# The first FFN stage with its convolution out of step: pieces over all channels, a ring of product halves, the spectrum at the batch boundary

**Trace summary.** One profiled execution on the slowest core, in us unless ns is written; L12 is line 12 of the kernel. 1 busy time (PEld: TensorE's weight loads), 2 busy tenths in 40 slices (PEclk: granted clock), 3 DMA queues, 4 the chain that ended last, 5 costly groups with the idle time before them and its releaser, 6 DMA issues. The chain is left out here.

```text
span 2623.2 us, 31768 instructions
## 1 busy us (share of the span) xinstructions
PE 2490.2 (95%) x11026; PEld 2000.9 (76%) x11026; DVE 1486.7 (57%) x2577; ACT 990.5 (38%) x1700; POOL 691.8 (26%) x700
## 2 busy tenths in 40 slices
PE   6889999999999999799999999999899999999997
PEld 4467777777777777578778787777678888888886
DVE  7568788888788887546666666665542111211121
ACT  4544444544444444333333333333343222222222
POOL 4233233333322332224334434334010000000000
PEclk9989999999999999899999999999899999999999
DMA  5711111111111110512222222222311110110111
GB/s 181 240 47 37 54 56 37 37 37 37 37 37 68 42 37 17 208 49 81 97 80 81 95 85 101 87 80 97 117 33 33 33 25 7 32 32 0 32 16 16
DMA packets 85499, 164.97 MB, mean 63 GB/s; under 512 B 12892, under 2 KB 13148, under 8 KB 85062
## 3 DMA queue, kind: packets, MB, share of 16 engines
q1 hardware_dynamic: 75718, 139.05, 15.3%
q0 software_dynamic: 9728, 25.24, 4.2%
HBM read 94.84 MB, written 66.28 MB: 61 GB/s over the span
## 5 line engine op out<-in xcount | busy, mean ns | idle before, releaser
L756 DVE TENSOR_TENSOR cf_hidl<-cf_up,cf_hidh 128x512 fp32r<-128x512 f32 x128 | 88.5, 691 | 553.9 <-ACT cf_hidh L745 553.9
L727 PE MATMUL bf_acc<-weights,bf_hidh 128*128 128x512 f32 x1024 | 346.5, 400 | 1.2 <-DVE weights L182 1.2
L727 PE MATMUL af_acc<-weights,af_hidh 128*128 128x512 f32 x1024 | 345.7, 398 | 0.0
L217 PE MATMUL af_up<-af_xTh,weights 128*128 128x512 f32 x1024 | 323.3, 397 | 1.5 <-DVE af_xTl L770 1.5
L217 PE MATMUL bf_up<-bf_xTh,spectra 128*128 128x512 f32 x1024 | 322.9, 396 | 1.5 <-issue 1.5
L889 POOL TENSOR_TENSOR a_prl<-a_ta,a_prh 128x512 fp32r<-128x512 f32 x96 | 146.1, 1521 | 473.0 <-ACT a_prh L942 473.0
L1002 DVE TENSOR_TENSOR a_tb<-spectra_raw,a_zs 128x512 f32<-128x512 f32 x288 | 260.3, 930 | 3.3
L217 PEld LDWEIGHTS bf_up<-bf_xTh,spectra 128*128 128x128 f32 x1024 | 193.2, 189 | 49.1 <-issue 1.8
L727 PEld LDWEIGHTS bf_acc<-weights,bf_hidh 128*128 128x128 f32 x1024 | 192.8, 188 | 45.7 <-DVE weights L182 1.4
L727 PEld LDWEIGHTS af_acc<-weights,af_hidh 128*128 128x128 f32 x1024 | 192.9, 188 | 45.4
L217 PEld LDWEIGHTS af_up<-af_xTh,weights 128*128 128x128 f32 x1024 | 191.2, 189 | 45.3 <-issue 1.9
(11 more groups left out here) (180 smaller groups left out, 4550.3 us busy)
## 6 DMA issues: line engine op xcount, KB each, us to landing
tokens<-in_x SPq DMA_DIRECT2D x16, 1024.0 KB, 5.6
y_mid<-tokens SPq DMA_DIRECT2D x16, 1024.0 KB, 4.3
tokens<-y_mid SPq DMA_DIRECT2D x16, 1024.0 KB, 7.8
b_x<-in_x SPq DMA_DIRECT2D x16, 1024.0 KB, 5.3
out<-rk_u SPq DMA_DIRECT2D x16, 1024.0 KB, 4.3
tokens<-rows_by_rank SPq DMA_DIRECT2D x16, 512.0 KB, 4.3
weights_raw<-in_W SPq DMA_DIRECT2D x4, 1024.0 KB, 12.8
weights_raw<-in_W SPq DMA_DIRECT2D x8, 512.0 KB, 8.5
```

Of the source, the lines that this page charges most:

```text
L217: last = pe.matmul(out, a, b, start=(n == 0), stop=(n == len(pairs) - 1))
L727: last = pe.matmul(self.acc[t][:, :], a, b, start=(f == 0 and n == 0), stop=(f == self.nf - 1 and n == 2), skip_group_check=True)
L756: self.nc.vector.tensor_tensor(self.hid[1][:, f % 2, :], self.up[f % 2][:, :], self.hid[0][:, f % 2, :].bitcast(F32), ALU.subtract)\
```

**Old kernel.**

| what | value |
|---|---|
| median of three runs | 2623.73 us |
| the profiled execution's own time; its span | 2624.97 us; 2623.2 us |
| busy over the span: PE, DVE, ACT, POOL | 95%, 57%, 38%, 26% |
| mean granted clock | 0.981 |
| `y_mid` store of stage_a issued, first and fifteenth | 204.83 and 1017.31 us |
| so one batch of stage_a | 58.03 us (812.48 / 14) |
| twelve matmuls of 512 columns of one up product | 667.67 to 670.48 us, 0.234 us each |
| last y stored, next stage's first transpose, its first up product | 1076.33, 1086.78, 1093.62 us |

**Computes.**

```python
x = _layernorm(x)
# per batch b of 16
z  = ctx_1024[b] @ W_in + b_in                     # 77 x 512
fz = rfft(layernorm(z, g_ln, beta_ln), n=2 * L)    # L = 1024
h  = silu(pe @ Wp1 + bp1) @ Wp2 + bp2
wfh = rfft(window[:, None] * h, n=2 * L)
dcwhz = irfft(wfh * fz)[:L][idx]                   # 512 x 512, every second row
xr = silu(layernorm(x[b], g1, be1) @ W1a + b1a) @ W1b + b1b + x[b]
y  = xr * dcwhz
# then the second FFN on y, x + y, and the routed FFN
```

**Modification.**

- The convolution's group is now one piece over all 512 channels: six pieces, seven VectorE operations each, spread over the eight steps by quarters, three in each.
- The low half of a product goes from GpSimd to VectorE. The halves lie in a ring of four slots in place of six.
- The even and the odd rows of the context are stacked: the high half, the high half again and the low half of 39 (38) rows lie in 117 (114) partitions, and the table likewise, so that one matmul of 512 columns gives what three gave. `z_spectrum` is 4 matmuls of 512 columns. Its first half runs at the end of the batch before.
- Inverses 0 and 1 run at f = 7 into the side banks and are copied out by ScalarE; inverses 2 and 3 run at f = 1 of the next batch, where their y is made.
- The two layer norms become one from the same statistics (`DoubleLayerNorm`); ScalarE's squares go away and GpSimd has eight small operations.
- x is loaded and y stored by halves; the rows of the context are loaded in six transfers. The first two batches are peeled from the loop.

```diff
+def load_zn(at):
+    for ph, n in enumerate(ZPH):
+        for k, src in enumerate((zhi, zhi, zlo)):
+            sp.dma_start(zn[k * n:(k + 1) * n, ph, :].bitcast(F32), src[at, :][ph:CTX:2, :])\
+              .then_inc(s_zn, 16)
...
 # GpSimd
-            def body(b, i, par, last):
-                product_lo(b, 0)
-                if not last:
-                    ln0.pool(pool, b + 1, shift=True)
...
-                product_lo(b, 5)
-                if not last:
+            def body(b, i, par, first, last):
+                if not last:
+                    ln0.pool(pool, b + 1)
                     add_bias(b + 1, 1 - par)
...
 # ScalarE
+                    if f in (2, 3, 4, 6):
+                        product_hi(b, par, (2, 3, 4, 6).index(f), first)
+                    if f == 6 and not last:
+                        for t in (0, 1):
+                            hat_tile(b + 1, 1 - par, t)
+                            normalise(b + 1, 1 - par, t)
+                conv_copy(b, 0, first)
+                conv_copy(b, 1, first)
                 if not last:
                     ffn.input_hi(act, b + 1, 0)
                     ffn.input_hi(act, b + 1, 1)
                     hat_tile(b + 1, 1 - par, 2)
                     hat_tile(b + 1, 1 - par, 3)
+                product_hi(b, par, 4, first)
+                if not last:
                     ffn.input_hi(act, b + 1, 2)
                     ffn.input_hi(act, b + 1, 3)
+                    z_copy(b + 1, 0)
+                    z_copy(b + 1, 1)
+                product_hi(b, par, 5, first)
...
 # VectorE
-                    if f in GROUP_STEP:
-                        group(b, GROUP_STEP.index(f))
...
+            def body(b, i, par, first, last):
                 for f in range(NF):
                     ffn.hidden_lo(dve, b, f)
+                    if f == 1 and not first:
+                        y(b - 1, 1 - par, 2)
+                        y(b - 1, 1 - par, 3)
+                    if f == 7 and not last:
+                        ffn.input_lo(dve, b + 1, 2)
+                        ffn.input_lo(dve, b + 1, 3)
+                    for k in range(3 * f, 3 * f + 3):
+                        part(b, par, k, first)
+                    if f in (3, 4) and not last:
+                        dve.wait_ge(s_x[1 - par][f - 3], 16 * (i + 1))
+                        ln0.dve(dve, X[1 - par], b + 1, (2 * f - 6, 2 * f - 5))
+                    if f == 6 and not last:
+                        ffn.input_lo(dve, b + 1, 0)
+                        ffn.input_lo(dve, b + 1, 1)
                 for t in range(NT):
                     output(b, par, t)
                 dve.wait_ge(s_r, NT * b + NT)
                 dve.sem_inc(ffn.s_acc, 1)
+                product_lo(b, par, NP - 1)
+                y(b, par, 0)
+                y(b, par, 1)
...
 # TensorE
+                r = 3 * ZPH[ph]
+                for c in range(2):
+                    pe.matmul(ffn.side[c][:, :], fz[0:r, ph, c * P:(c + 1) * P], zn[0:r, ph, :],
+                              start=True, stop=True).then_inc(s_z, 1)
...
+            def inverse(b, par, t):
+                pe.wait_ge(s_p, NP * b + (3 if t < 2 else NP))
...
+            def body(b, i, par, first, last):
                 for f in range(NF):
                     ffn.up_product(pe, b, f)
                     if f == 0:
                         z_spectrum(b, 1)
+                    if f == 1 and not first:
+                        pe.wait_ge(s_zc, 4 * b + 4)
+                        inverse(b - 1, 1 - par, 2)
+                        inverse(b - 1, 1 - par, 3)
+                    if f == 7:
...
+                        inverse(b, par, 0)
+                        inverse(b, par, 1)
                     if f >= 2:
                         ffn.down_product(pe, b, f - 2)
...
                 ffn.down_product(pe, b, NF - 1)
+                if not last:
+                    z_spectrum(b + 1, 0)
```

More of the change, by code:

```diff
@@ L58 @@
 DH = D // 2
+ZPH = [len(range(ph, CTX, 2)) for ph in range(2)]
 RW = D + 2
@@ new lines, in __init__ @@
+        self.stats = sb(name + "_stats", [P, NT, 6])
+        self.mv = sb(name + "_mv", [P, NT, 2])
+        self.veps = sb(name + "_veps", [P, 2, NT])
+        self.rstd = sb(name + "_rstd", [P, 2, NT])
+        self.prod = sb(name + "_prod", [P, 2, NT])
+        self.shift = sb(name + "_shift", [P, 2, NT])
+        self.s_stats = sem(name + "_stats_done")
+        self.s_seen = sem(name + "_stats_seen")
+        self.s_mv = sem(name + "_mean_var_done")
+        self.s_veps = sem(name + "_veps_done")
@@ new lines, in __init__, with dve @@
+        self.s_rstd = sem(name + "_rstd_done")
+        self.s_prod = sem(name + "_mean_times_rstd")
+        self.s_shift = sem(name + "_shift_done")
+    def dve(self, dve, x, n, tiles):
+        for t in tiles:
+            self.nc.vector.bn_stats(self.stats[:, t, :], x[:, t, :]).then_inc(self.s_stats, 1)
+        dve.wait_ge(self.s_stats, NT * n + tiles[-1] + 1)
+        dve.sem_inc(self.s_seen, 1)
+        for t in tiles:
+            self.nc.vector.bn_aggr(self.mv[:, t, :], self.stats[:, t, :]).then_inc(self.s_mv, 1)
@@ new lines, in pool @@
+    def pool(self, pool, n):
+        pool.wait_ge(self.s_mv, NT * n + NT)
+        self.nc.gpsimd.tensor_tensor(self.veps[:, 0, :], self.mv[:, :, 1], self.const[:, 1, :], ALU.add)\
+            .then_inc(self.s_veps, 1)
+        self.nc.gpsimd.tensor_scalar(self.veps[:, 1, :], self.mv[:, :, 1], 1.0 + EPS, EPS * EPS, ALU.mult, ALU.add)\
+            .then_inc(self.s_veps, 1)
+        for k in range(2):
+            pool.wait_ge(self.s_veps, 2 * n + 1 + k)
+            self.nc.gpsimd.tensor_tensor(self.rstd[:, k, :], self.veps[:, k, :], self.const[:, 0, :],
+                                         ALU.pow).then_inc(self.s_rstd, 1)
+        for k in range(2):
+            pool.wait_ge(self.s_rstd, 2 * n + 1 + k)
+            self.nc.gpsimd.tensor_tensor(self.prod[:, k, :], self.mv[:, :, 0], self.rstd[:, k, :], ALU.mult)\
+                .then_inc(self.s_prod, 1)
+        for k in range(2):
+            pool.wait_ge(self.s_prod, 2 * n + 1 + k)
+            self.nc.gpsimd.tensor_tensor(self.shift[:, k, :], self.const[:, 2, :], self.prod[:, k, :],
+                                         ALU.subtract).then_inc(self.s_shift, 1)
@@ L366, in _ @@
             sp.dma_start(bp2[:, :], bcast(T["bp2"])).then_inc(s_bp2, 16)
-            for m in (m_dft, m_fz, m_inv):
-                m.load(sp)
+            m_dft.load(sp)
+            for ph in range(2):
+                sp.dma_start(fz_lo[:, ph, :], T["dft_z"][ph:ph + 2 * ZPH[0] - 1:2, ph * 2 * P:(ph + 1) * 2 * P])\
+                  .then_inc(s_fraw, 16)
+            m_inv.load(sp)
             sp.dma_start(g1c[:, :], T["g1"]).then_inc(s_cols, 16)
@@ L402, in _ @@
                     store_bias(sp, 0)
+                if n == 9:
+                    sp.wait_ge(s_flo, 1)
+                    for ph, r in enumerate(ZPH):
+                        sp.dma_start(fz[r:2 * r, ph, :].bitcast(F32), fz_lo[0:r, ph, :]).then_inc(s_fz, 16)
+                        sp.dma_start(fz[2 * r:3 * r, ph, :].bitcast(F32), fz[0:r, ph, :].bitcast(F32)).then_inc(s_fz, 16)
                 if n == 10:
@@ L475, in _ @@
                 m_wp2.split_hi(act, k)
-            for m in (m_dft, m_fz, m_inv):
-                m.split_hi(act, 0)
+            m_dft.split_hi(act, 0)
+            act.wait_ge(s_fraw, 32)
+            nc.scalar.activation(fz[0:ZPH[0], :, :], fz_lo[:, :, :], ACT.Copy).then_inc(s_fhi, 1)
+            m_inv.split_hi(act, 0)
             for n in range(ZT):
@@ L485, in _ @@
                   .then_inc(s_wh, 1)
[L486 to L498, removed]
             for k in range(KC):
@@ L578, in _ @@
                     m_wp2.split_lo(dve, n)
-                elif n < KH + 3:
-                    (m_dft, m_fz, m_inv)[n - KH].split_lo(dve, 0)
+                elif n == KH:
+                    m_dft.split_lo(dve, 0)
+                elif n == KH + 1:
+                    dve.wait_ge(s_fhi, 1)
+                    nc.vector.tensor_tensor(fz_lo[:, :, :], fz_lo[:, :, :], fz[0:ZPH[0], :, :].bitcast(F32),
+                                            ALU.subtract).then_inc(s_flo, 1)
+                elif n == KH + 2:
+                    m_inv.split_lo(dve, 0)
                 if n == KH + 3:
                     dve.wait_ge(s_x0, 16)
-                    ln0.dve(dve, X0, 0)
+                    ln0.dve(dve, X0, 0, range(NT))
                     dve.wait_ge(s_bp2, 16)
@@ L771, in input_lo, with batches_loop @@
                                      ALU.subtract).then_inc(self.s_xT, 1)
-def pairs_loop(eng, body, n):
-    with eng.Fori(0, n - 1) as i:
+def batches_loop(eng, body):
+    n = NB // 2
+    for par in range(2):
+        body(par, 0, par, par == 0, False)
+    with eng.Fori(1, n - 1) as i:
         for par in range(2):
-            body(2 * i + par, i, par, False)
+            body(2 * i + par, i, par, False, False)
```

(226 more changed lines are left out.)

203 lines of the change are left out of this document (62 added, 141 removed).

**Forecast.** TensorE was taken to bound the first stage: 4.2 us a batch saved, less 0.5, 16 times 3.7 is 59 us, less about 3 at the end, perhaps 1 or 2 back at the start: 2568 us, range 2555 to 2594.

**After the run.** The kernel now needs 1.5% less time.

The changed kernel takes 2586.27 us (median of 4 runs, 2584.44 to 2587.04) against 2624.49 us for the kernel before (4 runs, 2622.03 to 2628.33): the ratio is 0.9851, 95% interval 0.9839 to 0.9863, or 38.2 us less.

A forecast was written before the change was run, and what follows sets the result against it.

The forecast's parts named there:

- TensorE bounds the stage: First stage: TensorE is the bound, busy for 51.13 of 53.4 us, with one wait of 2.27 us a batch.
- The spectrum saves 1.9 us a batch: TensorE, spectrum: 2.84 us a batch becomes four matmuls of 512 columns, 0.94 us, saving 1.9 us.
- The wait of 2.27 us goes: TensorE ahead of the first inverse: its 2.27 us wait a batch for GpSimd's last low half should go.
- The leaner ScalarE and GpSimd work was off the path: ScalarE and GpSimd: their reduced work was not on the path; no saving was given for it.
- VectorE gets back about 5 us from GpSimd and then has some 50 us of work a batch: VectorE: without GpSimd's low halves 24 products and 18 additions regain about 5 us, leaving some 50 us of work a batch.
- 0.5 us a batch goes back to waits at the batch boundary: VectorE's fixed order, waiting for transposes ahead of the last hidden half, costs 0.5 us a batch.
- The ends: 3 us lost at the end, 1 or 2 won at the start: Last inverses and later weights cost about 3 us; shorter layer norm may give 1 or 2 back at the start.

**Why the prediction was right on the sign and the range, and too bold by a third.**

The prediction was 2568 us, with a range from 2555 to 2594; measured were 2586.27 against 2624.49 before. The main cause of the gain is that TensorE, which bounds the stage, lost a wait of 2.27 us in 15 of 16 batches and 1.9 us of matmuls in each. The cause of the shortfall is a new wait of 1.80 us in 15 of them, for two ScalarE copies queued behind an instruction that waits for TensorE: with the two copies put ahead of it the kernel took 2557.40 us.

- **TensorE bounds the stage.** Right. With the new wait taken away it was busy for 165.56 of 166.5 us, and the kernel took 2557.4 us.
- **The spectrum saves 1.9 us a batch.** Right in size: 2.84 us became 0.93. With each of its matmuls issued three times the kernel took 2608.7 us, 22.5 more, not 30. Of the missing 0.5 us a batch, 0.30 is a wait for ScalarE that the longer spectrum covers.
- **The wait of 2.27 us goes.** Right; only the last batch keeps a wait of this kind, 2.95 us where it was 3.15. It was the new order that did it: with the low halves back on GpSimd it stayed away in the other batches. In the kernel before with the last group of the product left out, the waits were gone and the time was 50.0 us lower.
- **The leaner ScalarE and GpSimd work was off the path.** No kernel here has the two layer norms back alone, so this was not tested; the account below closes within 0.1 us a batch without a term for it.
- **VectorE gets back about 5 us from GpSimd and then has some 50 us of work a batch.** The sign was right and both sizes a little high. It had 47.7 us of work a batch before and 47.8 after with six low halves more, so it got back about what they cost, 4 us. Of the 24 products only 18 had been slow; the other six took 0.69 us before too. The 18 went from 0.93 to 0.69 us, the additions rose from 0.74 to 0.80, as they now share the time with GpSimd's bias additions: a pair of them takes 3.49 us beside one and 1.42 alone. By the Trainium skill (SBUF — State Buffer, Who interferes with whom) a VectorE instruction with two SBUF inputs contends with a GpSimd instruction that reads SBUF; the trace agrees, with those two durations. But the move of the low halves was not needed: with them back on GpSimd, in the new order and with the bias additions spread between them, the kernel took 2579.4 us, 6.9 less.
- **0.5 us a batch goes back to waits at the batch boundary.** This is the step that failed, in size and in place. The waits cost 1.79 and 0.30 us, 2.1 in all. The small one is of the kind that was charged: ScalarE's last high half waits 1.08 us for VectorE, and the copies of the spectrum behind it come late. The large one had no term: the copies of the convolution stand in ScalarE's queue behind the high half of f = 7, which waits for the down product of f = 5. With the two copies ahead of that high half, and nothing else changed, the kernel took 2557.4 us, 28.9 less. VectorE, which the prediction charged, was busy for 90% of the time there, and only the 0.30 us was left. Both facts stood in the text of the kernel: the wait in `activate`, and the copies behind it in the diff.
- **Not in the sum: the clock.** In the kernel before, five of the waits of 2.27 us between 209 and 1017 us were followed by a stretch at 1.2 GHz that cost about 1.6 us each; a sixth such wait, in the first batch, and the wait of 3.15 us in the last were followed by one too. After the change only the last batch has a fall, behind its wait of 2.95 us; the others, with waits up to 1.80 us, have none. Six falls less are a gain of about 9 us, which hid more than a third of the 24 us that the waits cost above the 0.5 us a batch. Without this gain the time would be about 2595 us, an estimate, and above the range: that the range held was in part luck.
- **The ends: 3 us lost at the end, 1 or 2 won at the start.** Wrong. The first up product of the stage comes 5.7 us later (148.06 against 142.40). The first transpose is 2.0 us late already (137.42 against 135.43); then TensorE waits 4.1 us, where it waited 1.5, for the six small transfers of the context's rows, and makes the first spectrum, which now stands ahead of the first up product. At the end the wait for the last low half came as foreseen, 2.95 us, but the kernel before had one of 3.15 in its place and nothing was lost: the stage from its first product to the next stage's is 43.2 us shorter, where 16 batches of 2.55 us give 40.8.

The sum as measured, by batch: 1.9 and 2.27 us less, 2.1 us of new waits, 0.56 us less for the clock (five times 1.57 us in 14 batches): 2.6 us less, where the stores show 2.55. The 2.4 us by which the stage is shorter than its batches explain were not followed.

**What to carry to other kernels.**

When work moves to another step of a software pipeline, walk each in-order queue with it, and ask of every instruction what the one ahead of it waits for: here two copies that had their data cost 29 us because they stood behind a write to a buffer that was not yet free. An engine that is busy for 43% of the time (ScalarE, 71.42 of 166.5 us) can still hold the one that bounds the kernel; its share of busy time says nothing on that, its idle time ahead of the late instruction does. And a wait that vanishes from the engine in charge is worth more than its length where the clock falls behind it.

**What the runs showed of the hardware.**

- A wait of 2.27 us on a TensorE that is otherwise never idle was followed by a fall from 2.4 to 1.2 GHz in some batches and not in others (six of fifteen such waits, and from the second batch on in every third); each put matmuls of 512 columns at 0.43 us instead of 0.23 for some 3.5 us. Waits of 1.80 us, once a batch, were followed by none in three kernels, and two kernels whose TensorE was busy for over 99% of the stage's steady part had none there.
- Two VectorE additions of 128x512 with both inputs in SBUF took 3.49 us with two GpSimd additions beside them and 1.42 without. Not every such operation is slowed: a low half with both inputs in SBUF took 0.69 us at 649.82 us, inside a pair of GpSimd additions that ran from 648.65 to 651.65. Six GpSimd low halves a batch slowed VectorE by as much as doing them on VectorE cost (47.9 against 47.8 us busy a batch).
- Matmuls of 512 columns over 117 or 114 partitions, with the three fp32r passes stacked along them, came every 0.23 us, as those over 128 do. The spectrum's 24 matmuls of 256 columns over 77 partitions became 4 of 512: 2.84 us became 0.93.
